# Routing of a mixture-of-experts kernel computed in joint VectorE operations during the second to fourth group, and TensorE's loop over the chosen groups unrolled

## The edit

The routing of both layers is computed in joint operations (two layers, or six rows of eight, in one instruction) and is placed in groups 1 to 3 in whole, up to the tables of experts and their ends (`route_tables`), with the expert's turn added into each batch's code, so that the turns of groups (`turn0`, `turn3`) are shifted out of the codes instead of counted from the ends of groups. TensorE's `route_sums_` stands before the first pair instead of inside its last quarter. `route_sources`, which sets `tables_ready`, stands in the first pair instead of the fifth. `routing_in_pair` is gone. TensorE's loop over the chosen groups becomes a Python loop: four passes written out as straight code. The loops of the other engines stay. The diff is cut to its core:

```diff
             def route_sums_():
                 pe.wait_ge(route_slots, 1)
+                pe.wait_ge(hl_done, 2 * FIRST - 1)
                 ps = turn_ps[0]
                 pe.matmul(ps[0:1, 0:SLOTS0], code1, T1, start=True, stop=False)
                 pe.matmul(ps[0:1, 0:SLOTS0], code2, T2, start=False, stop=True)
-                pe.matmul(ps[0:1, COLS3:COLSW], code1, T3, start=True, stop=True)
+                pe.matmul(ps[0:1, COLS3:COLSW], code3, T3, start=True, stop=True)
                 for w, pos in enumerate((pos1, pos2)):
                     pe.matmul(ps[0:1, COLSP + NB * w:COLSP + NB * (w + 1)], pos, ident[0:NB, 0:NB], start=True, stop=True)
                 pe.matmul(ps[:, COLSW:COLSP], ones, TW, start=True, stop=True).then_inc(route_sums, 1)
...
                     up_gate_shared(g, xset, q)
-                    if first and q == 3:
-                        route_sums_()
                     mix(2 * q)
                     down_shared(g, q - 2)
...
             group(3, 1, e=SHARED, before=SHARED, xset=0)
+            route_sums_()
             pair_shared(FIRST, 1, first=True)
             pe.wait_ge(y_ready, 1)
             pe.wait_ge(route_read, 2)
...
             pe.wait_ge(tables_ready, 1)
             group(S0, 0, e=load_expert(FIRST_TWO[0]), after_shared=True)
             chosen_group(S0 + 1, 1, FIRST_TWO[1], FIRST_TWO[0])
-            with pe.Fori(0, NMIXED0) as m:
+            for m in range(NMIXED0):
                 for k in range(BODY):
                     chosen_group(S0 + 2 + BODY * m + k, k % 2, place_at(m, k), place_at(m, k - 1))
             chosen_group(S1 - 2, 0, LAST_TWO[0], place_at(NMIXED0 - 1, BODY - 1))
...
+            def route_groups():
+                ints = passed[:, 240:256].bitcast(I32)
+                STT(base1, i1, float(NB), colb, ALU.mult, ALU.add)
+                STT(base2, i2, float(NB), colb, ALU.mult, ALU.add)
+                dve.tensor_reduce(tops, totals, AX.X, ALU.max)
+                done(TS(ints, counts[:, 16:32], 0.0, None, ALU.add))
+                TT(largest, totals, spread(tops), ALU.is_ge)
+                done(TS(ints, ints, 1, None, ALU.logical_shift_right))
+                TT(largest, largest, eids, ALU.mult)
+                done(dve.tensor_copy(groups, ints.rearrange("b (a e) -> b a e", a=2)))
+                dve.tensor_reduce(index, largest, AX.X, ALU.min)
+                TS(present, groups, 0.0, None, ALU.is_gt)
+                done(STT(odd, groups, -2.0, totals, ALU.mult, ALU.add))
+                TT(largest, eids, spread(index), ALU.is_equal)
+                for a, b, k in ((each, sum1, 1), (sum1, sum2, 2), (sum2, upto, 4)):
+                    dve.tensor_copy(b[:, :, 0:k], a[:, :, 0:k])
+                    done(TT(b[:, :, k:E], a[:, :, k:E], a[:, :, 0:E - k], ALU.add))
+            def route_rotate():
+                four, wrapped = below[:, 0:4], parts6[:, 0:4]
+                TT(below, upto, each, ALU.subtract)
+                done(dve.tensor_copy(sums_of, upto[:, :, E - 1]))
+                TT(parts6[:, 0:4:2], upto[:, 0:4:2], largest[:, 0:1].broadcast_to([NB, 2, E]), ALU.mult)
+                TS(doubled, sums_of[:, 0:2], 2.0, None, ALU.mult)
+                done(TT(parts6[:, 1:4:2], below[:, 1:4:2], largest[:, 1:2].broadcast_to([NB, 2, E]), ALU.mult))
+                done(dve.tensor_reduce(shift, wrapped, AX.X, ALU.add))
+                TT(left, below[:, 4:6], spread(doubled), ALU.add)
+                done(TT(four, four, spread(shift), ALU.subtract))
+                done(TS(wrapped, four, 0.0, None, ALU.is_lt))
+                done(TT(wrapped, wrapped, spread(sums_of[:, 0:4]), ALU.mult))
+                done(TT(four, four, wrapped, ALU.add))
+            def route_places():
+                TT(ends, begins, groups, ALU.add)
+                STT(mask, groups, 2.0, ranks_, ALU.mult, ALU.is_le)
+                done(STT(places, begins, 2.0, ranks_, ALU.mult, ALU.add))
+                done(TT(left, left, places, ALU.subtract))
+                done(TT(left, left, mask, ALU.mult))
+                done(TT(places, places, left, ALU.add))
+                for t, at in ((places, 0), (turns, 3)):
+                    TT(parts6[:, at:at + 2], M12, t[:, 0:1].broadcast_to([NB, 2, E]), ALU.mult)
+                    op = TT(parts6[:, at + 2], M1, t[:, 1], ALU.mult)
+                done(op)
+                done(dve.tensor_reduce(pos_turn, parts6, AX.X, ALU.add))
...
+            def route_codes():
+                for code, turn_, base_ in ((code1, 3, base1), (code2, 4, base2), (code3, 5, base1)):
+                    STT(code, pos_turn[:, turn_:turn_ + 1], float(E * NB), base_, ALU.mult, ALU.add)
                 TS(T1, iota_slot, pos1, None, ALU.is_equal)
...
+            def route_tables():
...
+                numbers = iota_slot[:, 0:E].unsqueeze(1).unsqueeze(3).broadcast_to([NB, 2, E, E])
+                TS(last[:, 0], ends[:, 0], float(FULL0), None, ALU.min)
+                TS(whole3, ends[:, 1], float(FULL3), None, ALU.min)
+                done(TT(picks, by_turn(turns), numbers, ALU.is_equal))
+                STT(last[:, 1], whole3, float(NGATHER), whole3, ALU.is_ge, ALU.add)
+                done(TT(picks, picks, by_turn(present), ALU.mult))
+                for r in range(2, NMIXED3):
+                    STT(last[:, 1], whole3, float((NGATHER - 1) * r + 1), last[:, 1], ALU.is_ge, ALU.add)
+                    if r == 2:
+                        done(TT(terms, picks, by_turn(eids), ALU.mult))
+                done(dve.tensor_reduce(experts, terms, AX.X, ALU.add))
+                done(TT(terms, picks, by_turn(last), ALU.mult))
+                done(dve.tensor_reduce(left, terms, AX.X, ALU.add))
+                TS(chosen0[:, :], experts[0:1, 0], float(E + 1), float(E), ALU.add, ALU.min)
+                TS(chosen3[:, :], experts[0:1, 1], float(E), float(E - 1), ALU.add, ALU.min)
+                TS(end0[:, :], left[0:1, 0], 1.0, None, ALU.max)
+                done(TS(end3[:, :], left[0:1, 1], 1.0, None, ALU.add))
...
             def route_sources():
                 dve.wait_ge(route_read, 2)
-                done(TS(expert_of[:, :], source[:, :], 6, None, ALU.logical_shift_right))
+                TS(expert_of[:, :], codes[:, :], 6, E - 1, ALU.logical_shift_right, ALU.bitwise_and)
+                TS(source[:, :], codes[:, :], NB - 1, None, ALU.bitwise_and)
+                TS(turn0[:, :], codes[:, 0:2 * FULL0:2], 9, None, ALU.logical_shift_right)
+                done(TS(turn3[:, :], codes[:, SLOTS0:SLOTS0 + 2 * FULL3:2], 9, None, ALU.logical_shift_right))
                 TS(chosen_mixed0[:, :], expert_of[:, 2 * FULL0:SLOTS0], 1.0, None, ALU.add)
                 TS(chosen_mixed[:, :], expert_of[:, SLOTS0 + 2 * FULL3:SLOTS], 0.0, None, ALU.add)
-                TS(source[:, :], source[:, :], NB - 1, None, ALU.bitwise_and)
                 done(TS(high, expert_of[:, SLOTS0:SLOTS], float(E_GAP), float(BIAS_GAP), ALU.is_ge, ALU.mult))
                 STT(bias_at[:, :], expert_of[:, SLOTS0:SLOTS], float(BSLOTS), high, ALU.mult, ALU.add)\
                     .then_inc(tables_ready, 1)
...
-            def routing_in_pair(pair, q):
-                if (pair, q) == (0, 1):
-                    route_places()
-                elif (pair, q) == (0, 2):
-                    route_slots_()
-                elif (pair, q) == (0, 3):
-                    route_read_sums()
-                elif (pair, q) == (1, 1):
-                    route_turns()
-                elif (pair, q) == (1, 2):
-                    route_turns_rotated()
-                elif (pair, q) == (1, 3):
-                    route_picks(0)
-                elif (pair, q) == (2, 1):
-                    route_turn_ends(0)
-                elif (pair, q) == (2, 2):
-                    route_picks(1)
-                elif (pair, q) == (2, 3):
-                    route_turn_ends(1)
-                elif (pair, q) == (3, 1):
-                    route_passed(0)
-                elif (pair, q) == (3, 2):
-                    route_group_turns(0, turn0)
-                elif (pair, q) == (3, 3):
-                    route_passed(1)
-                elif (pair, q) == (4, 1):
-                    route_group_turns(1, turn3)
-                elif (pair, q) == (4, 2):
-                    route_sources()
...
                 if first:
                     hidden_lo(1, 2 * g - 1)
+                    route_read_sums()
...
-                    routing_in_pair((g - FIRST) // 2, q)
+                    if first and q == 1:
+                        route_sources()
...
+                        if between is not None:
+                            between()
...
             route_read_counts()
+            route_groups()
+            group(2, 0, add_before=add_shared, skipped=0, xset=0, between=route_rotate)
+            route_places()
             route_weights()
-            group(2, 0, add_before=add_shared, skipped=0, xset=0)
-            route_groups()
```

(78 more changed lines are left out.)

## What the kernel has to compute

```python
# layer 0
rw = softmax(router_logits)                 # cond_8: 64 batches x 8 experts
w, sel = top_k(rw, 2); w = w / w.sum(-1)
w = w / 12 + (1 - 1 / 12) * w               # same value, twice rounded
out = sum over e of dense_w[:, e] * ((gelu(x @ skill_gate[e]) * (x @ skill_up[e])) @ skill_down[e])
x = x + out + (gelu(x @ shared_gate) * (x @ shared_up)) @ shared_down    # width 1024
# layer 1: one 256x256 matrix per batch, mixed from eight masked ones
x = x + einsum('bnt,bot->bno', x, einsum('bg,got->bot', cond_8, weight * mask)) + bias
# layer 2
x = x + x @ W_base.T + b_base + lora(x, As, Bs, cond_8) * 2
# layer 3
e = argmax(cond_8, -1)
x = x + (silu(x @ W_up[e].T + b_up[e]) * (x @ W_gate[e].T + b_gate[e])) @ W_down[e].T + b_down[e]
```

## Where the time went without the edit

| what | value |
| --- | --- |
| median of three runs | 1245.14 us |
| the profiled execution, its own time | 1245.42 us |
| span of that execution in the trace | 1243.8 us |
| TensorE (PE) busy | 1184.5 us, 95% |
| VectorE (DVE) busy | 631.5 us, 51% |
| ScalarE (ACT) busy | 435.7 us, 35% |
| GpSimd (POOL) busy | 462.0 us, 37% |
| granted TensorE clock, mean of the span | 0.982 |
| granted clock, 200 to 204 us and 204 to 208 us | 0.50 and 0.87 |
| PE busy from 190 to 200 us | 0.68 us |
| DVE `bias_at` (last routing operation, sets `tables_ready`) starts | 165.78 us |
| last matmuls of `mix_weights` | 163.52 us |

### Profiler output for the unedited kernel

The page is one execution under the profiler, slowest core; times in us unless marked ns, Lnnn a source line. Parts: engine busy times, 40 slices in busy tenths (PEclk is TensorE's granted clock), DMA queues, the critical chain, the costliest instruction groups (busy, mean ns, idle before and its releaser), DMA issues.

```text
span 1243.8 us, 25839 instructions
## 1 busy us (share of the span) xinstructions
PE 1184.5 (95%) x7406; PEld 1010.2 (81%) x7407; DVE 631.5 (51%) x1152; ACT 435.7 (35%) x845; POOL 462.0 (37%) x296
## 2 busy tenths in 40 slices
PE   8978996999989999799998999999999999899998
PEld 7878995878768787687876888788999999688776
DVE  6668874544434445345453444446555555544443
ACT  5435531323222222222222222223223322466664
POOL 2346548603507208136080737001000000788850
PEclk9989998999989999899998999999999999999999
DMA  7248673632324413426134353116654447477753
GB/s 220 86 143 285 243 248 102 214 94 89 108 91 131 140 53 101 128 75 212 31 115 141 98 161 98 31 41 183 173 151 133 132 128 243 149 240 236 215 176 88
DMA packets 159587, 178.03 MB, mean 143 GB/s; under 512 B 68480, under 2 KB 134272, under 8 KB 157440
## 3 DMA queue, kind: packets, MB, share of 16 engines
q1 hardware_dynamic: 145808, 126.83, 33.3%
q0 software_dynamic: 13680, 49.81, 12.8%
HBM read 143.04 MB, written 33.55 MB: 142 GB/s over the span
## 4 chain that ended last, share of the span: by engine, by line
PE 86%; DVE 6%; issue 3%; POOL 2%; DMA 2%; SPq 1%; ACT 0%; POOLq 0%; DVEq 0%; ACTq 0%
PE bank L711 14%; PE bank L712 13%; PE bank L713 13%; PE bank L800 9%; PE bank L1151 6%; PE bank L781 5%; PE bank L732 4%; PE bank L799 3%; PE bank L1180 3%; PE bank L994 2%; PE bank L1129 2%; PE bank L851 2%; PE bank L853 1%; PE bank L852 1%; PE bank L802 1%
## 5 line engine op out<-in xcount | busy, mean ns | idle before, releaser
L558 POOL TENSOR_TENSOR W<-raw,one 128x1024 fp32r<-128x1024 f32 x79 | 150.3, 1902 | 589.0 <-DVE acc L1879 295.1
L1810 DVE TENSOR_TENSOR FS<-bank,FS 128x512 f32<-128x512 f32 (+1 forms) x200 | 133.9, 669 | 356.5 <-PE bank L713 316.7
L1241 ACT ACTIVATE FS<-bank 128x512 f32<-128x512 f32 (+1 forms) x200 | 116.1, 581 | 366.7 <-PE bank L713 339.8
L711 PE MATMUL bank<-W,RS 128*128 (+1 forms) x512 | 205.1, 401 | 16.1 <-POOL W L560 10.1
L712 PE MATMUL bank<-W,RS 128*128 (+1 forms) x512 | 203.6, 398 | 12.7 <-issue 12.7
L713 PE MATMUL bank<-W,RS 128*128 (+1 forms) x512 | 203.0, 396 | 0.0
L560 POOL TENSOR_TENSOR W<-raw,W 128x1024 fp32r<-128x1024 f32 x79 | 191.3, 2422 | 6.2
L800 PE MATMUL bank<-W,RS 128*128 x480 | 189.9, 418 | 0.0
L1251 ACT ACTIVATE RS<-bank 128x512 fp32r<-128x512 f32 x128 | 76.7, 599 | 157.4 <-PE bank L781 157.4
L711 PEld LDWEIGHTS bank<-W,RS 128*128 128x128 f32 x512 | 97.5, 190 | 41.0 <-issue 21.9
L711 PE MATMUL bank<-RS,W 128*128 128x256 f32 x448 | 129.4, 289 | 0.0
(11 more groups left out here) (233 smaller groups left out, 2077.5 us busy)
## 6 DMA issues: line engine op xcount, KB each, us to landing
raw<-in_w POOLq DMA_DIRECT2D x87, 512.0 KB, 4.2
acc<-in_w SPq DMA_DIRECT2D x70, 512.0 KB, 4.8
mixes<-acc SPq DMA_DIRECT2D x16, 1024.0 KB, 4.8
W<-mixes SPq DMA_DIRECT2D x16, 1024.0 KB, 6.1
FS<-in_xT SPq DMA_DIRECT2D x200, 64.0 KB, 2.8
chosen_rows<-acc SPq DMA_DIRECT2D x64, 128.0 KB, 1.8
acc<-chosen_rows SPq DMA_DIRECT2D x128, 64.0 KB, 2.1
acc<-in_b SPq DMA_DIRECT2D x8, 640.0 KB, 10.7
```

The costliest lines, as they stand in the source:

```text
L558: pool.tensor_tensor(hi, raw[:, k, :], ones_like(PIECE), ALU.mult).then_inc(done, 1)
L711: pe.matmul(ps, ah, bh, start=(i == 0), stop=False)
L1241: act.activation(gl[h][:, 0:n], gate_ps[h][:, 0:n], ACT.Gelu_apprx_tanh).then_inc(gelu_done, 1)
L1810: TT(hid[h][:, 0:n], up_ps[h][:, 0:n], gl[h][:, 0:n], ALU.mult).then_inc(hid_done, 1)
```

## Forecast, written ahead of the run

TensorE, busy for 95% of the span, was taken as the bound, so its stops and slow clock counted. 11.5 + 12 + 26 + 3 - 5 = 48 us off 1245.1 gave 1197 us, range 1187 to 1213 us.

## On the chip

Run time went down by 4.3%.

The kernel after takes 1190.93 us (median of 4 runs, 1190.24 to 1191.90), the one before 1244.35 us in the same comparison. The ratio is 0.9574, 95% interval 0.9556 to 0.9593: 53.4 us less. The profiled execution took 1191.90 us, its span is 1190.3 us.

What follows compares the result with a forecast made beforehand.

Steps and rivals of the forecast that it cites:

- TensorE's jumps back: At three jumps back in TensorE's loop, straight code removes 17.3 us of instruction waits and 9 us of half clock: 26 us.
- The subtraction of 2 us: 2 us taken off the gain for the jumps of the other engines' loops, which would now show.
- The first expert's weights: GpSimd loads and splits them before the last pair ends: 10.1 us of TensorE waiting and about 2 us half clock returned.
- The masks in the first pair: Making the routing's masks in the fourth group removes TensorE's 8.3 us wait and 3.3 us of half clock: 11.5 us.
- 3 us off for a VectorE with too much to do: Groups 2 and 3: VectorE needs 9.6 and 11.2 us in 9.4 us periods, plus 5 us of tables; 3 us lost.
- The pairs that mix weights: These pairs lose the tiny operations from VectorE: about 3 us back.
- The way to end slower: Code fetched too slowly during expert loads, about 1 us stall in each of 64 groups, about 1262 us; slower: chance 0.04.

## Afterwards

### Why the prediction was nearly right, and where its steps missed

Forecast were 1197 us and a gain of 48 us; measured were 1190.93 us and 53.4 us. The main cause of the gain is that TensorE no longer stands still in four places, nor works at half clock behind three of them: 8.3 us of waiting for the routing's masks, 10.1 us for the first expert's weights and 17.3 us for its own instructions at the loop's jumps are gone, and the 8.2 us in the pairs that mix weights fell to 0.7 us. In all it is idle for 40.9 us less and busy for 12.6 us less.

- **TensorE's jumps back, forecast 26 us less 2 us for the other engines' loops; 25.6 us in the trace, 24.0 us by the run.** The forecast was 17.3 us of waits for instructions and 9 us of half clock. With TensorE's loop put back alone the kernel took 1214.94 us, with 17.0 us of such waits, so the half clock was worth 7.0 us there (8.3 us by TensorE's busy time in the trace). A loop with a single jump cost 7.6 us. The subtraction of 2 us failed: VectorE, ScalarE and SyncE kept their loops, but TensorE waited for none of them in 514 us. What the forecast hadn't seen is that the price of a jump depends on where it stands. With the loop turned so that its two remaining jumps come twelve groups later, away from four loads of 512 KB, the kernel took 1191.39 us and each jump about 1 us. The price of the loop was mainly the place of its jump. Whether it was the loads there or the instruction that the jump lands on isn't shown, as both moved.
- **The first expert's weights, forecast 12 us; 11.6 us.** The forecast was that GpSimd, idle for 15.6 us, waited only for the semaphore that the routing sets last. With that one step put late again, the kernel took 1202.03 us and TensorE waited 10.2 us.
- **The masks in the first pair, forecast 11.5 us, and 3 us off for a VectorE with too much to do; the stretch up to the first mixing gained 8.4 us.** The 8.3 us wait and the half clock behind it (clock 0.50 and 0.59 before, 1.00 after) did go. That 8.4 is so close to the forecast sum of 8.5 (11.5 less 3) is luck, as the loss set against it came in another place than forecast. The forecast said that VectorE would have more work in the third and fourth group than fits, 9.6 and 11.2 us in periods of 9.4 us, and 5 us of tables. The trace has none of TensorE's waits there: VectorE was busy for 7.3 and 8.0 us of two such periods, with about 4.3 and 5.4 us of routing, and the tables took 2.7 us. The estimate was too high for small operations: joined and interleaved ones are issued about 0.08 us apart, against 0.20 us for one that is waited for, and at 0.20 us the thirty of the third group alone would take 6 us. Instead, TensorE lost 1.2 us at the start, where the second hidden product came at 18.63 us instead of 17.39 us, and waited 1.0 us in the first pair, behind VectorE operations held up by GpSimd: the routing's last step has one of 1 x 8 elements that took 2.37 us, and a product of 128 x 256 behind it took 2.59 us.
- **The pairs that mix weights, forecast 3 us; 8.2 us.** This term was sized too low, and it is most of the 5.4 us by which the forecast missed. The trace of the kernel before had its price, in a row of TensorE's waits:

```profile
PE bank L866 <- DVE acc L1840: 8.2, 8, 1.5
```

TensorE waited 8.2 us for VectorE's copies before and 0.7 us after; VectorE's busy time in the stretch fell from 74.19 to 56.96 us. Fifty unused small operations in these pairs brought the wait to 11.9 us and the kernel to 1209.52 us, and with GpSimd's start on the experts late again the wait stayed at 0.7 us. The direction is shown, the exact share of the 8.2 us is not.

- **The way to end slower** (straight code fetched too slowly, a stall of 1 us in each of 64 groups) did not occur: no wait for instructions is left in the chosen groups, even with 374 GB/s of DMA traffic.

The last point in rows. This is the kernel after over the stretch from which the loop put back took its first gap; SyncE's four loads are just as close, and TensorE is busy throughout:

```profile
326.00:331.00 5.00, 5.00 (x28) 4.24 (x27) 2.13 (x4) 1.20 (x2) 0.00 (x0) 1.00 0.27 56
331.00:336.00 5.00, 5.00 (x27) 4.19 (x27) 2.68 (x5) 1.50 (x3) 0.00 (x0) 1.00 0.97 374
```

### What to carry to other kernels

A wait of TensorE for its own instructions, at regular intervals, is a loop's jump; look at what the DMA engines carry at that moment, and try the jump in another place, since moving it by twelve groups, away from a burst of loads, was worth as much here as writing the loop out. Price a stop with the half clock behind it, here 6 us of gap and 2 to 3 us for the slow work. List every row of the bottleneck's waits before pricing the terms: the one that was sized at 3 us stood there with 8.2 us. Look for the engine that idles before it does the work the bottleneck will wait for: GpSimd's 15.6 us of idle time for one late semaphore cost 11 us of the whole. And tiny operations on an engine that is half idle on average aren't free where it has to hand over a buffer in time.

### What the runs showed of the hardware that had not been expected

A jump back over sixteen groups cost 0.8 and 1.1 us at one place in the code, with at most 144 GB/s of traffic, and over 5 us at another, with some 300 GB/s. It took two packets of instructions more than straight code at the first place, and three at the second.

A small VectorE copy took fourteen times as long while GpSimd worked on two operands in SBUF. Before, in a pair (VectorE's timeline, then GpSimd's):

```profile
86.54 0.17 DVE L1585 COPY routing<-routing 64x2 f32<-64x2 f32 x1
86.62 0.16 DVE L1586 TENSOR_TENSOR routing<-routing 64x14 f32<-64x14 f32 x1
86.81 2.33 DVE L1585 COPY routing<-routing 64x4 f32<-64x4 f32 x1
```

```profile
86.72 2.40 POOL L596 TENSOR_TENSOR W<-raw,W 64x1024 fp32r<-64x1024 f32 x1 [3.03 <-ACT W L1263]
```

After, in the third group, where GpSimd has no such work:

```profile
28.70 0.17 DVE L1610 COPY routing<-routing 64x12 f32<-64x12 f32 x1
```

The copy that starts at 86.81 us ends when GpSimd's operation does, at 89.1 us. Other kinds were held up too: in the pairs of the kernel before, seven routing operations took 1.7 to 2.7 us. So the routing was also moved out of the time in which one of its operations could cost 2 us, all but its last step in the first pair. The Trainium skill's page "SBUF — State Buffer", section "Who interferes with whom", says that a VectorE copy in a 2-port perf mode, and a VectorE instruction with two inputs in SBUF, contend with GpSimd for one shared pair of ports, and that whoever issues first keeps the other blocked for its whole instruction; the trace agrees in the time, with 2.33 us beside 0.17 us.
